# Last attention: expert weights mixed through differences, the second batch's by ScalarE and GpSimd, and transposed x copied by ScalarE

## The diff under test

Three things in the last attention. The mixed weights are written as (first - last) x gate of first + last: GpSimd makes the six differences of pairs of experts once, in the block of the gates, and the gates' block works out which difference each batch needs. In each step DVE mixes only the first batch's weights, in one operation; for the second batch ACT scales the difference, now between its second exponential and xhat, and GpSimd adds the last expert's weights. ACT, and not DVE, copies transposed x out of PSUM; DVE subtracts the maximum in one operation, not in two halves.

```diff
@@ GpSimd's step, behind `wide`
+                if moe:
+                    for u, s in at(i, r, 1):
+                        _, last_at = nc.values_load_multi_w_load_instructions(
+                            moe["at"][0:1, 1, bass.ds(B2 * u + 1, 1)], engines=(mybir.EngineType.Pool,),
...
+                        wait(pool, wa_made, u + 1)
+                        wait(pool, v_done, u - 3)
+                        pool.tensor_tensor(Wc[:, s, 1, :], Wa[:, s, :], w_all[:, bass.ds(last_at[0], 3 * P)], ALU.add
+                                           ).then_inc(wc_pool_made, 1)
@@ PE, ahead of q and k
                     wait(pe, wc_made, u + 1)
+                    wait(pe, wc_pool_made, u + 1)
@@ ScalarE's step
-                if moe:
-                    for u, s in at(i, r, 0):
-                        wait(act, wc_made, u - 3)
-                        act.activation(Wa[:, s, 0, :], w_all[:, bass.ds(first_at[0], 3 * P)], ACT.Copy,
-                                       scale=moe["two"][:, 0, bass.ds(B2 * u, 1)])
...
-                if not moe:
-                    for u, s in at(i, r, 1):
-                        wait(act, xT_done, u + 1)
-                        wait(act, qk_done, u - 3)
-                        act.activation(xT[:, s, :], psTY[:, 0:P], ACT.Copy).then_inc(xT_kept, 1)
+                for u, s in at(i, r, 1):
+                    wait(act, xT_done, u + 1)
+                    wait(act, v_done if moe else qk_done, u - 3)
+                    act.activation(xT[:, s, :], psTY[:, 0:P], ACT.Copy).then_inc(xT_kept, 1)
                 if moe:
                     first_exp(i, r)
...
-                if moe:
-                    for u, s in at(i, r, 0):
-                        act.activation(Wa[:, s, 1, :], w_all[:, bass.ds(first_at[1], 3 * P)], ACT.Copy,
-                                       scale=moe["two"][:, 0, bass.ds(B2 * u + 1, 1)]).then_inc(wa_made, 1)
                 for u, s in at(i, r, 5):
                     wait(act, pt1_done, u + 1)
                     act.activation(PT[:, s % 2, 4:8, :].rearrange("p g n -> p (g n)"), psPT[:, :], ACT.Exp
                                    ).then_inc(pt1_kept, 1)
+                if moe:
+                    for u, s in at(i, r, 0):
+                        _, pair_at = nc.values_load_multi_w_load_instructions(
+                            moe["at"][0:1, 0, bass.ds(B2 * u + 1, 1)], engines=(mybir.EngineType.Activation,),
...
+                        wait(act, wc_pool_made, u - 3)
+                        act.activation(Wa[:, s, :], w_less[:, bass.ds(pair_at[0], 3 * P)], ACT.Copy,
+                                       scale=moe["two"][:, bass.ds(B2 * u + 1, 1)]).then_inc(wa_made, 1)
                 for u, s in at(i, r, 0) if moe else ():
                     wait(act, xT_done, u - 3)
                     act.activation(xhat[:, s, :], c.x[:, u, :], ACT.Identity, bias=c.nmr[:, bass.ds(u, 1)],
@@ VectorE's step
-                        wait(dve, xT_done, u + 1)
-                        wait(dve, v_done, u - 3)
-                        dve.tensor_copy(xT[:, s, :], psTY[:, 0:P]).then_inc(xT_kept, 1)
...
+                    if moe:
+                        dve.tensor_tensor(less[:, s % 2].rearrange("p (g j) k -> p g j k", j=4), S4,
+                                          mx4.unsqueeze(3).broadcast_to([P, 4, 4, S]), ALU.subtract
+                                          ).then_inc(less_made, 2)
+                        continue
...
-                        wait(dve, wa_made, u + 1)
-                        for b in range(B2):
-                            last = dve.scalar_tensor_tensor(
-                                out=Wc[:, s, b, :], in0=w_all[:, bass.ds(second_at[b], 3 * P)],
-                                scalar=moe["two"][:, 1, bass.ds(B2 * u + b, 1)], in1=Wa[:, s, b, :],
-                                op0=ALU.mult, op1=ALU.add)
-                        last.then_inc(wc_made, 1)
+                        wait(dve, v_done, u - 3)
+                        dve.scalar_tensor_tensor(
+                            out=Wc[:, s, 0, :], in0=w_less[:, bass.ds(pair_at[0], 3 * P)],
+                            scalar=moe["two"][:, bass.ds(B2 * u, 1)],
+                            in1=w_all[:, bass.ds(last_at[0], 3 * P)], op0=ALU.mult, op1=ALU.add).then_inc(wc_made, 1)
@@ the gates' block, GpSimd
+            for l in range(1, E):
+                for f in range(l):
+                    pool.tensor_tensor(moe["less"][:, l * (l - 1) // 2 + f, :],
+                                       w_all[:, f, :, :].rearrange("p j n -> p (j n)"),
+                                       w_all[:, l, :, :].rearrange("p j n -> p (j n)"), ALU.subtract
+                                       ).then_inc(less_made, 1)
+            pool.wait_ge(less_made, E * (E - 1) // 2)
```

More of the change, by code:

```diff
@@ L26 @@
 APART = -(2.0 ** 120)
-IN_RANGE = "at most four places of 384 columns, added up from products of 0 or 1 with 0, 384, 768 and 1152"
+IN_RANGE = "at most six places of 384 columns, added up from products of 0 or 1 with multiples of 384"
 def wait(eng, sem, n, last=None):
@@ L275, in attention @@
         if moe:
-            Wa, Wc = sb("weights_first", [P, RING, B2, 3 * P]), sb("weights_both", [P, RING, B2, 3 * P])
-            wa_made, wc_made, stored = sem("wa_made"), sem("wc_made"), sem("stored")
+            Wa, Wc = sb("weights_first", [P, RING, 3 * P]), sb("weights_both", [P, RING, B2, 3 * P])
+            wa_made, wc_made, wc_pool_made, stored = sem("wa_made"), sem("wc_made"), sem("wc_pool_made"), sem("stored")
             w_all = w["all"][:, :, :, :].rearrange("p e j n -> p (e j n)")
+            w_less = moe["less"][:, :, :].rearrange("p q n -> p (q n)")
         ctx_sb = None if moe else sb("ctxT", [P, RING, P])
@@ L416, in step @@
                         ALU.mult).then_inc(wide_made, 1)
+                if moe:
+                    for u, s in at(i, r, 1):
+                        _, last_at = nc.values_load_multi_w_load_instructions(
+                            moe["at"][0:1, 1, bass.ds(B2 * u + 1, 1)], engines=(mybir.EngineType.Pool,),
+                            min_val=0, max_val=3 * 3 * P, skip_runtime_bounds_check_because=IN_RANGE)
+                        wait(pool, wa_made, u + 1)
+                        wait(pool, v_done, u - 3)
+                        pool.tensor_tensor(Wc[:, s, 1, :], Wa[:, s, :], w_all[:, bass.ds(last_at[0], 3 * P)], ALU.add
+                                           ).then_inc(wc_pool_made, 1)
                 if not moe:
@@ L624, in step @@
             def step(i, r):
-                if moe:
-                    for u, s in at(i, r, 0):
-                        _, first_at = nc.values_load_multi_w_load_instructions(
-                            moe["at"][0:1, 0, bass.ds(B2 * u, B2)], engines=(mybir.EngineType.Activation,),
-                            min_val=0, max_val=3 * 3 * P, skip_runtime_bounds_check_because=IN_RANGE)
                 for u, s in at(i, r, 4):
@@ L703, in step @@
                                    ).then_inc(pt1_kept, 1)
+                if moe:
+                    for u, s in at(i, r, 0):
+                        _, pair_at = nc.values_load_multi_w_load_instructions(
+                            moe["at"][0:1, 0, bass.ds(B2 * u + 1, 1)], engines=(mybir.EngineType.Activation,),
+                            min_val=0, max_val=5 * 3 * P, skip_runtime_bounds_check_because=IN_RANGE)
+                        wait(act, wc_pool_made, u - 3)
+                        act.activation(Wa[:, s, :], w_less[:, bass.ds(pair_at[0], 3 * P)], ACT.Copy,
+                                       scale=moe["two"][:, bass.ds(B2 * u + 1, 1)]).then_inc(wa_made, 1)
                 for u, s in at(i, r, 0) if moe else ():
@@ L722, in step @@
                     for u, s in at(i, r, 1):
-                        _, second_at = nc.values_load_multi_w_load_instructions(
-                            moe["at"][0:1, 1, bass.ds(B2 * u, B2)], engines=(mybir.EngineType.DVE,),
+                        _, pair_at = nc.values_load_multi_w_load_instructions(
+                            moe["at"][0:1, 0, bass.ds(B2 * u, 1)], engines=(mybir.EngineType.DVE,),
+                            min_val=0, max_val=5 * 3 * P, skip_runtime_bounds_check_because=IN_RANGE)
+                        _, last_at = nc.values_load_multi_w_load_instructions(
+                            moe["at"][0:1, 1, bass.ds(B2 * u, 1)], engines=(mybir.EngineType.DVE,),
                             min_val=0, max_val=3 * 3 * P, skip_runtime_bounds_check_because=IN_RANGE)
-                        wait(dve, xT_done, u + 1)
-                        wait(dve, v_done, u - 3)
-                        dve.tensor_copy(xT[:, s, :], psTY[:, 0:P]).then_inc(xT_kept, 1)
                 for u, s in at(i, r, 4):
@@ L2407, in gate_constants, with mixture_gates @@
         run(pool.memset(moe["place"][:, e:e + 1], float(e * 3 * P)))
-def mixture_gates(c, name, sems, wg1, bg1, wg2, bg2, bias_w, moe, scale, E=4, TOP_K=2):
```

(41 more changed lines are left out.)

## What the kernel has to compute

```python
pooled = hidden_states.mean(axis=1)
logits = relu(pooled @ Wg1 + bg1) @ Wg2 + bg2
vals, idx = top_k(logits, 2)
sm = softmax(vals)
weights = zeros_like(logits).at[arange(B)[:, None], idx].set(sm)

def moe_proj(W, b):
    Wc = einsum('be,ecd->bcd', weights, W)
    bc = weights @ b
    return einsum('btc,bcd->btd', hidden_states, Wc) + bc[:, None, :]
# q, k, v = moe_proj(...), 16 heads of 8, softmax(q k^T / sqrt(8)) v, then @ Wo + bo, added to x
```

## The kernel as it stood

| | |
|---|---|
| time, median of 3 runs | 2056.22 us (2054.8 to 2058.62) |
| the profiled execution's own time | 2057.28 us |
| its span in the profile | 2055.5 us |
| mean granted PE clock | 0.946 |
| busy share PE / DVE / ACT / POOL | 89% / 80% / 64% / 55% |

### One profiled run, no edit

One profiled execution on the slowest core, in us unless ns is written; L12 is line 12 of the kernel. 1 busy time (PEld: TensorE's weight loads), 2 busy tenths in 40 slices (PEclk: granted clock), 3 DMA queues, 4 the chain that ended last, 5 costly groups with the idle time before them and its releaser, 6 DMA issues. The chain is left out here.

```text
span 2055.5 us, 79917 instructions
## 1 busy us (share of the span) xinstructions
PE 1823.5 (89%) x31023; PEld 1441.6 (70%) x31023; DVE 1642.9 (80%) x3978; ACT 1311.6 (64%) x3796; POOL 1133.1 (55%) x1424
## 2 busy tenths in 40 slices
PE   5999976989999969999989995899995762899998
PEld 4777754657888858888867773788884552677776
DVE  6988877877888868888856667677775997799998
ACT  4676665656666646665645554566663872799997
POOL 6777754876565525555558882763663243333332
PEclk9999997999999989999999998899997886899999
DMA  5222212001212139000001110125762520000000
GB/s 128 54 54 54 53 39 54 8 18 53 88 54 88 43 58 58 1 1 1 1 20 39 41 38 14 46 106 176 236 231 81 146 78 9 7 14 19 19 19 24
DMA packets 185354, 116.72 MB, mean 57 GB/s; under 512 B 82556, under 2 KB 177432, under 8 KB 181272
## 3 DMA queue, kind: packets, MB, share of 16 engines
q1 hardware_dynamic: 173656, 74.27, 15.6%
q0 software_dynamic: 8064, 35.97, 5.1%
q10 hardware_dynamic: 3264, 1.38, 0.3%
HBM read 83.28 MB, written 28.27 MB: 54 GB/s over the span
## 5 line engine op out<-in xcount | busy, mean ns | idle before, releaser
L1621 POOL TENSOR_TENSOR L1f_hl<-L1f_h,L1f_hh 128x512 fp32r<-128x512 f32 x128 | 167.2, 1306 | 125.8 <-DVE L1f_hh L1633 125.8
L1580 ACT ACTIVATE L1f_h<-L1f_H,L1f_w_b 128x512 f32<-128x512 f32 x192 | 132.5, 690 | 100.9 <-PE L1f_H L1033 95.7
L412 POOL TENSOR_TENSOR L3f_wide<-L3f_flat,head_of_row 128x512 f32<-128x512 f32 x64 | 66.8, 1043 | 188.4 <-PE L3f_S L487 168.8
L1633 DVE CAST L1f_hh<-L1f_h 128x512 fp32r<-128x512 f32 x192 | 124.7, 656 | 34.6 <-ACT L1f_h L1580 32.5
L2006 DVE TENSOR_TENSOR L2f_both_h<-L2f_both_G,L2f_both_act 128x512 f32<-128x512 f32 x114 | 78.7, 690 | 76.2 <-ACT L2f_both_act L1981 75.7
L1981 ACT ACTIVATE L2f_both_act<-L2f_both_A 128x512 f32<-128x512 f32 x114 | 68.2, 598 | 104.7 <-PE L2f_both_G L1033 104.7
L412 POOL TENSOR_TENSOR L1a_wide<-L1a_flat,head_of_row 128x512 f32<-128x512 f32 x64 | 66.6, 1040 | 109.6 <-ACT L1a_flat L695 109.6
L719 DVE TENSOR_REDUCE L1a_mx<-L1a_S 128x16 f32<-128x1024 f32 x64 | 78.4, 1224 | 55.3 <-PE L1a_S L487 55.3
L1898 POOL DMA_INDIRECT token_y<-L1f_w_w,L2f_both_token x88 | 88.3, 1003 | 52.6 <-DVE L1f_w_w L2025 31.6
L971 DVE COPY_PREDICATED L2a_weights<-L2a_mask_raw,L2a_S 128x1024 f32<-128x1024 int32 x64 | 86.6, 1353 | 14.5 <-PE L2a_S L888 14.5
L621 ACT ACTIVATE L1a_probs_T<-L1a_PT 128x512 f32<-128x512 f32 x64 | 38.2, 597 | 92.5 <-PE L1a_PT L451 92.5
(11 more groups left out here) (560 smaller groups left out, 6847.7 us busy)
## 6 DMA issues: line engine op xcount, KB each, us to landing
L0a_mask_raw<-mask SPq DMA_DIRECT2D x256, 32.0 KB, 2.0
expert_split<-L1a_split_halves SPq DMA_DIRECT2D x7, 1152.0 KB, 6.1
L2f_both_xhat<-sorted_x SPq DMA_DIRECT2D x22, 258.0 KB, 3.1
sorted_x<-L1f_zero SPq DMA_DIRECT2D x4, 1408.0 KB, 23.3
L0a_ctxT<-ctx_T SPq DMA_DIRECT2D x64, 64.0 KB, 1.9
L1a_ctxT<-ctx_T SPq DMA_DIRECT2D x64, 64.0 KB, 1.9
L1a_mask_raw<-mask SPq DMA_DIRECT2D x256, 0.1 KB
L2a_ctxT<-ctx_T SPq DMA_DIRECT2D x64, 64.0 KB, 2.1
```

The lines of the kernel that those rows point to most:

```text
L412: pool.tensor_tensor(wide[:, s], flat[:, s, :].rearrange("p (b n) -> p b n", b=B2).unsqueeze(2).broadcast_to([P, B2, 4, S]), c.head_of_row ...
L1580: act.activation(h[:, q % 3, :], psH[:, q % 2, :], ACT.Relu, bias=b1[:, q:q + 1]).then_inc(h_kept, 1)
L1621: pool.tensor_tensor(hl[:, q % 3, :], h[:, q % 3, :], hh[:, q % 3, :], ALU.subtract).then_inc(hl_pool, 1)
L1633: dve.tensor_copy(hh[:, q % 3, :], h[:, q % 3, :]).then_inc(hh_made, 1)
```

## Timing with the edit

Run time went up by 1.3%.

| | before | after |
|---|---|---|
| time, median of 8 runs | 2055.57 us | 2082.02 us |
| ratio, with its 95% interval | | 1.0131 (1.0117 to 1.0146) |
| the profiled execution's own time | 2057.28 us | 2079.22 us |
| its span in the profile | 2055.5 us | 2077.5 us |
| mean granted PE clock | 0.946 | 0.945 |

The kernel is 26 us slower. One of the eight runs before took 2530.78 us, and the ratio leaves it out. The last attention grew by 23.6 us in the two profiled executions, whose spans differ by 22.0 us. The block of the gates ahead of it, which the change edits too, took 20.8 us before and 22.0 after (from VectorE's last operation of the stage ahead at 1732.21 and 1729.34 us to that memset at 1753.00 and 1751.36), and all that lies ahead of it, stages that the change leaves alone, was 2.9 us shorter in the execution after.

A forecast was written before the change was run, and what follows sets the result against it. The prediction took a loop between PE and ACT in the last attention as the bound: 4.94 us a step against about 4.4, some 0.54 more over some 60 steps, 33 us, giving 2089 us, range 2072 to 2103.

The forecast's parts named there:

- by load the step would shrink: Last attention: by busy time DVE would come to some 3.7 us a step, ACT to some 4.0, below PE's 4.2.
- A ring from PE's transpose of xhat through PE's work, the exponential and xhat back to the transpose: Last attention: this once-a-step loop had about 0.2 us of slack; the scaled copy now stands in it.
- PE's share of it: Last attention: PE's own work fills the first 3.2 us of the loop through xhat and doesn't shrink.
- ACT would stand idle where the old copies stood: Last attention: ACT waits for PE where its old first and second scaled copies stood; no size given.
- The sum, 4.94 us a step against about 4.4, 33 us: Last attention: 3.24 + 0.50 + 0.62 + 0.48 + about 0.1 us, some 0.54 us more in some 60 steps.
- the copy, put at 0.62 us: Last attention: ACT's remaining scaled copy, between second exponential and xhat, adds 0.62 us to the loop.
- the hand-over, put at 0.1 us: Last attention: handing over at the end of the loop, after xhat, takes about 0.1 us.
- GpSimd's addition is off the path: Last attention: GpSimd's new addition doesn't set the step, as GpSimd is busy 22.61 us of 70.
- The six differences beside the gates: Block of the gates: preparing the differences with six GpSimd operations costs nothing.
- The way to the other side: Last attention: ACT doesn't hold PE's transpose; PE's 0.2 us idle a step is saved, 2044 us; chance of faster 0.08.

## Afterwards

### Why the prediction was right: the order on ScalarE, not the work

The change took work off VectorE and ScalarE and still made the kernel 1.0131 (1.0117 to 1.0146) times as long, 2082.02 us against 2055.57. The direction and the cause of it were forecast; some sizes and a second ring, below, were not. **The cause is the place of one operation: ScalarE's scaled copy of the weights, which the change put between its second exponential and xhat.** There it lies in a ring that comes back to itself once a step. Moved to ahead of the exponential, with all else of the change kept, the kernel took 2043.48 us beside 2051.09 before (0.9951); and the kernel before, with nothing altered but its own scaled copy moved behind the exponential, went to 2075.23 us (1.0112).

- *All three engines are nearly full, and by load the step would shrink: DVE to 3.7 us, ACT to 4.0, PE's 4.2.* By busy time of 70 us at 4.81 us a step they came to 3.9, 4.05 and 4.2, and none set the step. The 3.7 isn't what the prediction's own rows give: 68.62 of 70 us at 4.41 us a step are 4.3, less 0.62 and 0.28 they leave 3.4. With the scaled copy ahead of the exponential DVE came to 3.6 us, since one of two mixing operations in a row saved only 0.53 us (1.14 us for both, 0.61 for one); in the changed kernel the mixing took up to 0.87 us, which makes the rest.
- *A ring from PE's transpose of xhat through PE's work, the exponential and xhat back to the transpose, with 0.2 us of slack before.* Right: the changed kernel's chain of waits is this ring and holds nothing else, and PE waits 0.57 us for xhat in each step.
- *PE's share of it is 3.2 us and doesn't shrink.* Right: from 1903.29 to the end of the transposed scores at 1906.54 it took 3.25 us.
- *ACT would stand idle where the old copies stood.* Right for the place ahead of the second exponential (0.59 us a step); at the first copy's old place no wait appeared.
- *The sum, 4.94 us a step against about 4.4, 33 us.* The terms that were mis-sized are the copy, put at 0.62 us, and the hand-over, put at 0.1 us. From start to start the copy took 0.50 us, since the next operation of ACT begins before the last one's record has ended, and from xhat's end to the transpose there were 0.06 us. The ring is 4.81 us, 0.40 us above the 4.41 of before; times the 60 steps that hold the whole ring that is 24 us, of 26 measured. The forecast of 2089 us was 7 us too high for this.
- *GpSimd's addition is off the path.* Right: GpSimd does it in 1.0 us a step in both kernels with a step of 4.31 us too.
- *The six differences beside the gates, taken as nothing.* Not quite: GpSimd is done with them 14 us before it is needed again, but two operations of VectorE ran beside them and took 1.13 and 1.08 us instead of 0.29 each. PE's long group of multiplications behind them began 2.18 us and not 1.07 us after the first of the two started, so this term was about 1.1 us.
- *The way to the other side: PE isn't held by ACT, and its idle time of 0.2 us a step is saved, 2044 us.* It didn't happen in the change as it stands, where ScalarE held PE. Once the copy is out of the ring it happens in part: 4.31 us a step, 0.1 us less than before, and 2043.48 us beside 2051.09, 8 us less and not 12.

What the prediction didn't have is that there are two such rings. With the scaled copy behind xhat, out of the ring named, the kernel still took 2072.62 us (1.0094) and 4.79 us a step: the copy then delayed ScalarE's copy of V, for which PE's q and k multiplications wait, and PE stood 0.26 us a step there instead. The longer mixing on VectorE is ruled out by the same run: it took 0.61 us there, as before the change, and the step was as long. Behind the copy of V as well, in neither ring, the copy was free again: 2046.92 us beside 2052.85 (0.9972), 4.31 us a step. Both places between the second exponential and the copy of V cost the time, and both places tried outside that stretch give the gain of the rest of the change.

The copy of transposed x, moved to ScalarE by the change, had no part: back on VectorE, the ratio was 1.0130 (1.0111 to 1.0150) instead of 1.0131. How much each other part (one mixing operation less on VectorE, one subtraction in place of two, one scaled copy less on ScalarE) gives of the 0.5% wasn't separated.

### What to carry to other kernels

In a software pipeline, busy shares don't say what an operation costs; its place in its engine's order does. Before moving one, follow the ring in which two engines wait for each other once a step, add up its pieces from start to start, and keep off it whatever isn't needed there: half a microsecond of copying was free in the place where ScalarE would have waited for PE, and right behind it cost 0.50 us a step in the changed kernel (4.31 to 4.81) and 0.43 us in the kernel before (4.41 to 4.84, 24 us in all). Then look for the next ring through the same engine, as taking an operation out of the first needn't take it out of the second.

### What the runs showed of the hardware

**VectorE beside GpSimd.** VectorE's mixing operation has two SBUF inputs. It took 847 ns in the mean in the changed kernel, where before it took 624 with the same shape:

```profile
L751 DVE SCALAR_TENSOR_TENSOR L3f_weights_both<-L3f_w_less,L3f_w_two,L3f_w_all 128x384 f32 x64 | 54.2, 847 | 2.0 <-issue 2.0
```

In the steady steps of the changed kernel it runs beside GpSimd's addition of the output bias, which begins 0.01 us ahead of it and lasts 0.47 us:

```profile
1900.46 0.47 POOL L441 TENSOR_TENSOR x_all<-x_all,L3f_w_bo 128x128 f32<-128x128 f32 x1
1900.47 0.87 DVE L751 SCALAR_TENSOR_TENSOR L3f_weights_both<-L3f_w_less,L3f_w_two,L3f_w_all 128x384 f32 x1
```

With the scaled copy ahead of the exponential this addition had ended (1899.71 + 0.47 = 1900.18) before the mixing began at 1900.23, and the mixing took 0.61 us. So the overlap goes with 0.26 us more; it cost no time here, since VectorE wasn't in either ring. It is larger in the gates' block, where two operations of VectorE with two SBUF inputs ran beside GpSimd's differences of 0.99 us each and took nearly four times their 0.29 us of before:

```profile
1731.28 1.13 DVE L2455 TENSOR_TENSOR L3f_gate_mean_nmr<-ln_neg_mean_rstd,L3f_w_mean_of 128x128 f32<-128x128 f32 x1 [1.78 <-PEq L2599]
1732.33 1.08 DVE L2458 TENSOR_TENSOR L3f_w_mean_rstd<-ln_rstd,L3f_w_mean_of 128x128 f32<-128x128 f32 x1
```

And in one step of the kernel with the copy of transposed x back on VectorE, the mixing came first (1909.46, GpSimd's addition at 1909.64): it took 0.64 us and the addition 0.77 instead of 0.46, so there GpSimd had the delay. The Trainium skill, page SBUF — State Buffer, section "Who interferes with whom", says that a VectorE instruction with two SBUF inputs contends with a GpSimd instruction that reads SBUF, that the port pair which the two share is an exclusive lock, and that the order of issue decides who is blocked. The traces agree with it in these three places. No run here tested it by itself, and the profile's spans on GpSimd are rough.
